# First butterfly stage of tiles 3 to 7 on GpSimd instead of DVE, with the products in SBUF

### What does this kernel compute?

```python
def fwht(x):                      # Walsh-Hadamard over the last dim, here 1024
    h = 1
    while h < n:
        x = x.reshape(-1, n // (2 * h), 2, h)
        a, b = (x[..., 0, :], x[..., 1, :])
        x = jnp.stack([a + b, a - b], axis=-2).reshape(-1, n)
        h *= 2
    return x / sqrt(n)

gate = bitlinear(x, w_gate)       # int8-like activations, ternary weights, 256 -> 1024
up = bitlinear(x, w_up)
intermediate = jax.nn.silu(gate) * up
out = bitlinear(fwht(intermediate), w_down)     # 1024 -> 256
x = x + out
```

### Which lines change?

For tiles 3 to 7 the first butterfly stage (an add and a subtract of 128x512) is done by GpSimd, right ahead of its second stage of the same tile. DVE's product of these tiles is written in both halves to SBUF, into the space of the down weights' float copy (`wf[2]`), which is no longer needed once they are quantised; even and odd tiles have a buffer each. Before, the lower half went to SBUF and the upper back into PSUM. PE's up matmul of the upper half may now start when the product of the tile before is made, and no longer when its first stage is done. Tiles 0 to 2 are as before.

```diff
--- before.py
+++ after.py
@@ -72,6 +72,7 @@
 LAST = B - 1
 LEAD = 5
 LATE = B - NJ
+POOLED = 3
 
 
 def build(nc, x_h, ctx_h, ctxt_h, first_h, second_h, ind_h, wg_h, wu_h, wd_h, out_h):
@@ -260,6 +261,7 @@
         inter_ok = sem("inter_ok")
         bf1_ok = sem("bf1_ok")
         bf2_ok = sem("bf2_ok")
+        bf1p_ok = sem("bf1p_ok")
         odd_ok = sem("odd_ok")
         oscale_ok = sem("oscale_ok")
         wprod_ok = sem("wprod_ok")
@@ -302,6 +304,10 @@
 
         def scale_at(b):
             return ftiny[:, 2 if b == LAST else b % 2, :]
+
+        def product_at(b, hf):
+            at = 1024 * (b % 2) + 512 * hf
+            return wf[2][:, at:at + 512]
 
         def spread_at(b):
             return it_last if b == LAST else it
@@ -604,9 +610,19 @@
                     rstd_ffn(b - 3)
                 head_factor(b - 1)
 
+            def pooled_first_stage(b):
+                pool.wait_ge(inter_ok, 2 * (b + 1))
+                pool.wait_ge(bf2_ok, 2 * (b - 1))
+                for half, op in enumerate((ALU.add, ALU.subtract)):
+                    nc.gpsimd.tensor_tensor(bf1[b % 2][:, 512 * half:512 * half + 512], product_at(b, 0),
+                                            product_at(b, 1), op).then_inc(bf1p_ok, 1)
+
             def second_stage(b):
                 src, to = chunks(bf1[b % 2], 2), chunks(bf2[b % 2], 2)
-                pool.wait_ge(bf1_ok, 2 * (b + 1))
+                if b < POOLED:
+                    pool.wait_ge(bf1_ok, 2 * (b + 1))
+                else:
+                    pool.wait_ge(bf1p_ok, 2 * (b - POOLED + 1))
                 after(pool, itp_ok, b - 1)
                 for m, op in enumerate((ALU.add, ALU.subtract)):
                     nc.gpsimd.tensor_tensor(to[:, m, :, :], src[:, 0, :, :], src[:, 1, :, :], op).then_inc(bf2_ok, 1)
@@ -621,6 +637,8 @@
             rstd_ffn(B - 3)
             head_factor(B - 1)
             for b in range(2, B + 2):
+                if POOLED <= b < B:
+                    pooled_first_stage(b)
                 if b < B:
                     second_stage(b)
                 out_scale(b - 2)
@@ -787,7 +805,7 @@
 
             def transposed(b):
                 if b == LAST:
-                    pe.wait_ge(bf1_ok, 2 * B)
+                    pe.wait_ge(inter_ok, 2 * B)
                 else:
                     after(pe, it_ok, 2 * b)
                 for m in range(2):
@@ -815,6 +833,8 @@
             def up_product(b, hf):
                 if hf == 0:
                     after(pe, inter_ok, 2 * b - 1)
+                elif b > POOLED:
+                    pe.wait_ge(inter_ok, 2 * b)
                 else:
                     after(pe, bf1_ok, 2 * b)
                 product_half(b, 1, hf, up2[hf])
@@ -1083,8 +1103,12 @@
                         token_step(token, n)
 
             def product(b):
-                after(dve, bf1_ok, 2 * b)
-                for hf, to in enumerate((lower, up2[1])):
+                if b < POOLED:
+                    after(dve, bf1_ok, 2 * b)
+                else:
+                    dve.wait_ge(wneg_ok, 3)
+                    after(dve, bf1p_ok, 2 * (b - 1 - POOLED))
+                for hf, to in enumerate((lower, up2[1]) if b < POOLED else (product_at(b, 0), product_at(b, 1))):
                     dve.wait_ge(silu_ok, 2 * b + 1 + hf)
                     dve.wait_ge(up_ok, 2 * b + 1 + hf)
                     nc.vector.tensor_tensor(to[:, :], up2[hf][:, :], sg[:, b % 2, 512 * hf:512 * hf + 512], ALU.mult
@@ -1188,7 +1212,6 @@
                     third_stage(LAST)
                 if i + 3 < B:
                     product(i + 3)
-                    first_stage(i + 3)
             hidden_scale(LAST)
             last_half()
             for b in range(LAST - 1, B):
```

### What does the profiler show before the change?

One profiled execution on the slowest core, in us unless ns is written; L12 is line 12 of the kernel. 1 busy time (PEld: TensorE's weight loads), 2 busy tenths in 40 slices (PEclk: granted clock), 3 DMA queues, 4 the chain that ended last, 5 costly groups with the idle time before them and its releaser, 6 DMA issues.

```text
span 146.0 us, 3214 instructions
## 1 busy us (share of the span) xinstructions
PE 120.0 (82%) x1148; PEld 78.8 (54%) x1161; DVE 118.6 (81%) x308; ACT 95.8 (66%) x140; POOL 74.1 (51%) x88
## 2 busy tenths in 40 slices
PE   6999999997889888877875469739499999989682
PEld 2349646661655455544441328338196968779560
DVE  5794391588376899999999999999999999997831
ACT  6603496378878978979387841826609797876940
POOL 7071036010949496977979989925406064270100
PEclk9999999999999999999999757999959999999977
DMA  4999998100000000000000000000010101101012
GB/s 116 378 419 415 361 260 81 27 2 2 4 0 2 4 0 4 0 0 7 2 0 0 0 0 0 4 0 0 0 38 0 36 7 36 36 4 36 0 36 72
DMA packets 3507, 8.73 MB, mean 60 GB/s; under 512 B 824, under 2 KB 2408, under 8 KB 2852
## 3 DMA queue, kind: packets, MB, share of 16 engines
q1 hardware_dynamic: 2724, 4.99, 10.6%
q10 hardware_dynamic: 576, 3.42, 6.9%
q0 software_dynamic: 192, 0.12, 0.6%
HBM read 6.90 MB, written 1.05 MB: 54 GB/s over the span
## 4 chain that ended last, share of the span: by engine, by line
PE 23%; DVE 16%; POOL 5%; ACT 4%; issue 3%; DVEq 0%; ACTq 0%; POOLq 0%
PE pair L804 6%; PE pair L830 6%; PE pair L872 5%; PE pair L796 3%; DVE ftiny L1116 2%; POOL small L579 2%; POOL cmat L612 2%; ACT wf L501 1%; PE pair L845 1%; DVE x L1025 1%; DVE cmat L991 1%; DVE dt L1108 1%; DVE pair L1090 1%; DVE cmat L1108 1%; DVE cmat L1097 1%
## 5 line engine op out<-in xcount | busy, mean ns | idle before, releaser
L991 DVE TENSOR_TENSOR cmat<-pair,dt 128x512 f32<-128x512 f32 x32 | 20.4, 685 | 11.1 <-ACT dt L439 6.1
L579 POOL TENSOR_TENSOR small<-small,mhalf 128x16 f32<-128x16 f32 x8 | 24.4, 3048 | 8.9 <-DVE small L1018 8.9
L439 ACT ACTIVATE dt<-pair 128x512 f32<-128x512 f32 x32 | 18.4, 606 | 5.6 <-PE pair L689 3.3
L804 PE MATMUL pair<-wq,xqt 128*128 128x512 bf16 x58 | 16.8, 408 | 4.0 <-ACT wf L474 3.3
L830 PE MATMUL pair<-second,dt 128*128 128x128 f32 x112 | 15.5, 297 | 4.6 <-DVE dt L1108 4.6
L830 PEld LDWEIGHTS pair<-second,dt 128*128 128x128 f32 x112 | 15.1, 210 | 6.4 <-issue 5.8
L612 POOL TENSOR_TENSOR dt<-dt 128x512 f32<-128x512 f32 x8 | 10.2, 1292 | 12.1 <-DVE dt L1097 12.1
L612 POOL TENSOR_TENSOR cmat<-cmat 128x512 f32<-128x512 f32 x8 | 10.5, 1330 | 7.3 <-DVE cmat L1097 7.3
L696 PE MATMUL pair<-cmask,identb 128*128 128x512 bf16 x28 | 10.8, 385 | 3.2 <-ACT dt L439 3.2
L635 PE MATMUL pair<-busy 128*128 128x512 bf16 x39 | 11.7, 470 | 1.5 <-POOL busy L546 1.3
L474 ACT ACTIVATE wf<-pair,gsc 128x512 f32<-128x512 f32 x16 | 11.0, 696 | 2.4 <-PE pair L804 2.4
(11 more groups left out here) (138 smaller groups left out, 284.2 us busy)
## 6 DMA issues: line engine op xcount, KB each, us to landing
vaug<-ctx_in_dram SPq DMA_DIRECT2D x1, 1095.5 KB, 9.9
x<-x_in_dram SPq DMA_DIRECT2D x2, 512.0 KB, 5.6
ctxt<-ctxt_in_dram SPq DMA_DIRECT2D x1, 1024.0 KB, 8.2
wf<-wg_in_dram ACTq DMA_DIRECT2D x1, 1024.0 KB, 5.8
wf<-wu_in_dram ACTq DMA_DIRECT2D x1, 1024.0 KB, 10.1
wf<-wd_in_dram ACTq DMA_DIRECT2D x1, 1024.0 KB, 16.4
out_dram<-outb SPq DMA_DIRECT2D x8, 128.0 KB, 1.9
grhs<-indb SPq DMA_DIRECT2D x1, 384.0 KB
```

What stands on the lines that cost most here:

```text
L439: nc.scalar.activation(dt_[:, n % (2 * NJ), :], expo_bank[n % 2][:, :], ACT.Exp).then_inc(exp_ok, 1)
L579: nc.gpsimd.tensor_tensor(small[:, u, 7, :], small[:, u, 4, :], mhalf[:, :], ALU.pow).then_inc(hfac_ok, 1)
L804: last = nc.tensor.matmul(to[:, :], xqt[:, b, c, :], wq[n][:, I * c + 512 * hf:I * c + 512 * hf + 512], start=(c == 0), stop=(c == EC - 1))
L991: nc.vector.tensor_tensor(cmat[:, j, :], qk_bank[j][:, :], dt_[:, (NJ * b + j) % (2 * NJ), :], ALU.mult).then_inc(c_ok, 1)
```

### How long did it take before?

| | |
|---|---|
| median of 3 runs | 147.69 us (147.38 to 149.17) |
| profiled execution, its own time | 147.79 us |
| its span in the trace | 146.0 us |
| busy PE / DVE / ACT / POOL | 120.0 / 118.6 / 95.8 / 74.1 us |
| L1097, first stage: DVE, 128x512 | 684 ns each |
| L612, second stage: POOL (GpSimd), 128x512 | 1292 to 1330 ns each |
| L1090, product: DVE, 128x512 | 687 to 692 ns each |

### Did it help?

Change in run time: +0.81%.

| | before | after |
|---|---|---|
| median of 20 runs each | 147.50 us | 148.59 us (147.97 to 150.01) |
| ratio after / before | | 1.0081, 95% interval 1.0056 to 1.0107 |
| profiled execution / its span | 147.79 / 146.0 us | 148.59 / 146.8 us |
| busy DVE | 118.6 us | 114.5 us |
| busy POOL (GpSimd) | 74.1 us | 86.8 us |

The kernel became 0.8% slower. DVE lost 4.1 us of busy time, GpSimd's busy time rose by 12.7 us, and neither figure says where the time went.

The account below looks back on a forecast made before the run. DVE bounds until about 109 us, then PE. About 0.95 us gained, about 1.25 us given back: +0.1 to +0.3 us, about 147.9 us, or 146.5 us if the clock holds; expected 147.4 us, 146.0 to 148.9.

Parts of the forecast that it names:

- Removed from DVE: 1.28 us per tile.: In the feed-forward stage, DVE sheds 1.28 us for each of tiles 3 to 7; its product costs the same wherever it writes.
- PE arrives at the tail some 0.95 us earlier: After tile 3 PE is nearly always busy, so it should reach the end of the kernel about 0.95 us sooner.
- the gain at tile 3: About 0.95 of the 1.28 us is gained, as DVE's maximum of tile 1 awaits Hadamard matmuls ending near 99.3 us.
- GpSimd's cost for the first stage, 2.5 us.: GpSimd needs 2.5 us for a tile's first butterfly stage where DVE took 1.28 us.
- The last tile gives back 1.25 us.: Last tile's path from product to transposes grows by about 1.25 us; GpSimd's second stage ends near 131.2 us.
- From 109 us on PE is the limit and DVE's further savings are slack.: From tile 4 PE is busy 5.91 of 6.00 us, so DVE's further savings bring nothing.
- The clock.: A shorter PE gap keeps tile 2's Hadamard product at 2.1 us, not 3.43: another 1.4 us off, 146.5 us; four in ten.
- The way to slower that I named: PE's wait before the last tile's transposes slows the last two Hadamard products by 1.3 us or more each: about 151 us.

### Why was the prediction wrong: GpSimd's extra work stretched DVE's own instructions?

**Main cause.** The measured slowdown, 148.59 against 147.50 us (ratio 1.0081), has two parts. One was forecast: the first stage of the last tile takes 1.25 us longer on GpSimd. The other wasn't: while GpSimd runs its adds, DVE's elementwise operations with both input and output in SBUF are held up. Quantising the tokens of tile 6 took 2.03 us instead of 0.62, and of tile 7 one operation took 1.13 us instead of 0.35. This removes what DVE gained and more: the third stage of tile 3 begins 1.13 us later than before, and DVE's product of the last tile 0.78 us later, where the forecast had 0.95 us earlier. The two parts make the last tile's transposes end 2.03 us later in the trace; 1.26 us of this came back, as the last 16 down matmuls took 1.91 us in the profiled execution after and 3.17 us in that before, at a lower granted clock. Nothing in the forecast counted on that. Without it the spans of this pair of executions would have differed by about 2 us instead of 0.8, so that the time ended as near to the forecast 147.4 us as it did is in part luck.

Three comparisons show the cause. With the whole change and only a wait added that keeps GpSimd idle during these operations, the kernel took 145.73 us where the kernel before took 147.63 us on the same chip (ratio 0.9926, interval 0.9870 to 0.9982). Of two kernels that differ in this wait alone, both with the last tile's first stage on DVE, the one without it took 147.70 us (4 runs) and the one with it 144.54 us (10 runs). With nothing of the change but two useless pairs of GpSimd adds at these moments, the kernel before rose by 1.4% (interval 0.9 to 1.9). So it is GpSimd's being busy at that moment, and not the place of the product, that costs the time.

**Removed from DVE: 1.28 us per tile.** Right: ten instructions went, and the product cost 1.28 us for both halves in SBUF as it did before.

**"PE arrives at the tail some 0.95 us earlier": the gain at tile 3, carried over to PE.** This is the step that failed; the tail came 0.78 us later. The first half held: the maximum of tile 1 began 0.89 us earlier (99.31 against 100.20 us), released by the Hadamard matmuls as forecast (by the rows these ended at 99.42 us and not near 99.3, which makes the gain 0.86 us). But I took the operations that follow on DVE at their old durations, and so put GpSimd's effect on them at nothing; it was 1.41 us in the tokens of tile 6, less 0.38 us in the residual add ahead of them (0.80 us before, 0.42 after), and 0.78 us in those of tile 7. They don't depend on the change in any way that semaphores show, and so I carried the gain over them unchanged. GpSimd's work, which had ended at 102.86 us, now went on to 104.27 us and covered them. With GpSimd held back and the last tile on DVE as well, the stretch from the third stage of tile 1 to that of tile 2 shrank by 1.1 us against the kernel before (7.34 us instead of 8.46), and the kernel took 144.54 us, 1.0% to 2.1% less than the kernel before; this step of the sum was sound apart from the contention.

**GpSimd's cost for the first stage, 2.5 us.** Right: 2.50 us for the pair. The Trainium skill, in "GPSIMD Engine Reference", section "Elementwise — side-by-side cycle accounting", has the fp32 `tensor_tensor` add at 1.96 times DVE's time, measured at 2048 elements; the trace agrees, 1.25 us each against 0.64 for 128x512.

**The last tile gives back 1.25 us.** Right: from the end of its product to the end of its transposes passed 5.87 us instead of 4.62, and moving only this tile made it 5.86. But GpSimd's second stage, forecast to end near 131.2 us (the terms give 131.3), ended at 133.03, as the product before it came later and not earlier. In time the last tile's longer path is worth 1.2 us: with GpSimd held in both, the kernel took 145.73 us with this tile's first stage on GpSimd and 144.54 us with it on DVE.

**From 109 us on PE is the limit and DVE's further savings are slack.** Right in the steady part: from tile 4's Hadamard matmuls to tile 5's passed 6.13 us before and after, with DVE now idle 1.5 us per tile in three gaps (0.48, 0.18 and 0.83 us). At tile 3's third stage it failed: the stretched DVE operations made PE wait 0.42 us where it had not waited before.

**The clock.** I gave four in ten to PE keeping its full clock in tile 2's Hadamard matmuls, worth 1.4 us (by the rows, 3.43 less 2.11, it is 1.3). It didn't: they took 3.65 us, and the shorter gap that I had made the condition didn't come, 2.33 us instead of 2.06. With GpSimd held and the last tile on DVE the gap was 0.94 us and they took 2.11 us. The other kernels don't make a rule of this. The slow stretch stood one tile earlier in the kernel with only the last tile back on DVE (3.75 us behind a gap of 3.46 us) and in the whole change with GpSimd held (3.42 us behind 2.75), while a gap of 3.45 us there had no slow stretch behind it in the kernel with both of these edits, nor had one of 2.74 us in the second run of the whole change. What moves it stays open, and with it how much of the hold's gain is clock. Holding GpSimd takes the whole change from a ratio of 1.008 (or 1.015, in a second run) to 0.993, which is 2.3 to 3.3 us, while the stretched token operations sum to 2.2 us (1.41 and 0.78), and one slow Hadamard product less is worth 1.3 us. It isn't all clock: with the last tile on DVE, executions with a mean granted clock near 0.965 took 145.07 to 145.34 us with the hold and 147.45 to 148.47 us without.

**The way to slower that I named** (PE's new wait at the last tile lowers the clock of the last two Hadamard products, about 151 us) wasn't seen: they took 1.95 and 2.00 us, as before.

The Trainium skill has the mechanism, in "SBUF — State Buffer", section "Who interferes with whom": DVE and GpSimd share one pair of SBUF ports, held for a whole instruction; a DVE instruction takes it if it runs in a 2-port mode, which `tensor_scalar` from SBUF to SBUF can, or if both its inputs are in SBUF and GpSimd reads SBUF; with one SBUF input, outside those modes, it doesn't contend. The trace agrees on each: `tensor_scalar` 128x256 0.33 to 1.45 us, the residual add of two SBUF tensors 0.42 us alone and 0.80 to 1.33 us where GpSimd was already at work, but the third stage and the product, each with one input in PSUM, 1.28 us whether GpSimd works or not.

### What carries over to other kernels?

Before work is moved from DVE to GpSimd, list what DVE does during the new GpSimd time: an elementwise DVE instruction that stays wholly in SBUF may last until the GpSimd instruction beside it is over, here up to 1.45 us for one that needs 0.33. Nothing in the waits shows it; compare the mean of one instruction with its largest. A wait that keeps the helper idle for the short stretch can be worth more than the work moved: here it turned 0.8% over the kernel before into 0.7% under it, and with the last tile, where GpSimd's slower add stood on the path, left on DVE, into 1.6% under it.

### What did the hardware show that I had not expected?

- Two DVE operations of 0.33 and 0.29 us, back to back beside two GpSimd adds of 1.27 and 1.31 us, took 1.45 and 1.24 us: each ended 0.1 to 0.2 us behind the end of one GpSimd instruction. The first DVE operation had begun 0.03 us ahead of the GpSimd one by the trace, and was held up all the same.
- It goes both ways, but GpSimd lost little: its pair of adds took 2.81 us in place of 2.50 where DVE's residual add stood beside the start, and that add kept its 0.42 us.
- DVE's operations on 128x1 (0.20 us), its statistics (0.42 us) and its maximum over 128x1024 in PSUM (1.23 us) kept their times beside GpSimd.
